# Graph hops of a two-layer model: four buffers, updates one chunk later, factors spread in two rounded halves, x1 in whole 128-row transfers

### What does this kernel compute?

```python
def _graph_gcn(x, row, col, gw, gb, n_nodes):
    deg = jax.ops.segment_sum(jnp.ones(row.shape[0], x.dtype), col, num_segments=n_nodes)
    dis = jnp.maximum(deg, 1.0) ** (-0.5)
    norm = dis[row] * dis[col]
    x_i = x[col]
    x_j = x[row]
    alpha = jnp.tanh(x_i @ gw[:x.shape[1]] + x_j @ gw[x.shape[1]:] + gb)
    msg = norm[:, None] * alpha * x_j
    return jax.ops.segment_sum(msg, col, num_segments=n_nodes)
...
x1 = emotions_feat @ W1 + b1
gnn_out = x1
for kk in range(NUM_K):            # 4 hops
    gnn_out = gnn_out + _graph_gcn(gnn_out, row, col, gate_w[kk], gate_b[kk], n_nodes)
```

### What was edited?

It touches `graph_layer` alone. `ah` and `al` get four buffers. VectorE's update of the finished half, and the dots, are made one chunk step later (`LATE`). The target factors are rounded to a high and a low part of type float32r, both are spread on diagonals, and two products per bank in float32r take the place of one in float32; the row spread comes before chunk 8 instead of chunk 7, and ScalarE's copy of it behind the last chunk's `ah` instead of ahead of that of chunk 8. x1 is loaded in nine transfers of 128 rows and a last one of 112 and 13 rows (before: each chunk in two transfers of 112 and 13 rows), `gb` ahead of them, and VectorE begins on nine of the ten chunks.

```diff
 
 def graph_layer(nc, tag, g, cnt, dram):
 
-    HOPS, HALF, RING = 4, TC // 2, 3
+    HOPS, HALF, RING, LATE = 4, TC // 2, 4, 2
     HWID = (HALF * TP, HALF * TP)
     K, T = range(HOPS), range(TC)
+    ABW = -(-HALF * TP // 4) * 2
     with Phase(nc, tag) as p:
         steps = [(k, h, c) for k in K for h in range(2) for c in T]
         nth = {step: n for n, step in enumerate(steps)}
         halves = [(k, h) for k in K for h in range(2)]
         ld, consts = p.raises("ld", ["gb"], 16), p.raises("consts", ["zero", "one", "ident"])
-        x1s = p.raises("x1", T, 32)
+        x1s, x1_last = p.raises("x1", T[:-1], 16), p.raises("x1_last", ["g"], 32)
         counted, degrees, rdegrees, root = (p.raises(n, [n]) for n in ("counted", "degrees", "rdegrees", "root"))
         bias_ready = p.raises("bias_ready", ["first"] + [(k, n) for k in K for n in (1, 0)])
         diag_ready = p.raises("diag_ready", ["first"] + [(k, n) for k in K for n in (1, 0)])
@@ -1435,7 +1436,8 @@
         ident, ones = p.sb("ident", [P, P]), p.sb("ones", [P, P])
         deg, rdeg, dis, z = (p.sb(n, [P, TC]) for n in ("deg", "rdeg", "dis", "z"))
         ga, gs, gsb = p.sb("ga", [P, TC]), p.sb("gs", [P, TC]), p.sb("gsb", [P, TC])
-        diag = p.sb("diag", [P, TC, TP])
+        diag, ones_r = p.sb("diag", [P, 2, 2, 2 * ABW], F32R), p.sb("ones_r", [P, P], F32R)
+        gah, gal = p.sb("gah", [P, TC], F32R), p.sb("gal", [P, TC], F32R)
         ab = p.sb("ab", [P, TM])
         th = p.sb("th", [P, 2, HALF * TP])
         af = p.sb("af", [P, 4, HALF * TP])
@@ -1443,15 +1445,16 @@
         bank = p.banks(8)
         block = p.block()
         BANKS = ((0, 1, 2, 3, 4), (5, 6, 7, 0, 1))
-        AB, ABW = ((2, 3), (5, 6)), -(-HALF * TP // 2)
+        AB = (2, 3), (5, 6)
         cols = lambda h: slice(h * HALF * TP, h * HALF * TP + HWID[h])
 
         @block.sync
         def _(e):
             e.dma_start(flat(gw[:]), dram["gate_w"][0:1].broadcast_to([P, 2 * NH])).then_inc(gld.sem, 16)
-            for c in T:
-                move(e, g[:, c], dram["x1"][nodes(c)], x1s.sem)
             e.dma_start(gb[:], dram["gate_b"].broadcast_to([P, HOPS])).then_inc(ld.sem, 16)
+            for c in T[:-1]:
+                e.dma_start(g[:, c], dram["x1"][c * TP:c * TP + P]).then_inc(x1s.sem, 16)
+            move(e, g[:, TC - 1], dram["x1"][nodes(TC - 1)], x1_last.sem)
             for k in K[1:]:
                 e.wait_ge(*diag_ready[k - 1, 1])
                 e.dma_start(flat(gw[:]), dram["gate_w"][k:k + 1].broadcast_to([P, 2 * NH])).then_inc(gld.sem, 16)
@@ -1468,6 +1471,8 @@
             e.memset(ga[:], 0.0)
             e.memset(gs[:], 0.0).then_inc(consts.sem)
             e.memset(ones[:], 1.0)
+            e.memset(ones_r[:].bitcast(F32), 1.0)
+            e.memset(diag[:, :, :, HALF * TP:2 * ABW].bitcast(F32), 0.0)
             e.memset(ab[:, N:TM], 0.0)
             identity(e, ident, consts)
 
@@ -1483,8 +1488,9 @@
 
                 e.wait_ge(*diag_ready[name])
                 for n, b in enumerate(AB[h]):
-                    at, w = h * HALF * TP + n * ABW, min(ABW, HALF * TP - n * ABW)
-                    m = e.matmul(bank[b][:, 0:w], ones[:], flat(diag[:])[:, at:at + w], start=True, stop=True)
+                    cut = slice(n * ABW, (n + 1) * ABW)
+                    e.matmul(bank[b][:, 0:ABW], ones_r[:], diag[:, 1, h, cut], start=True, stop=False)
+                    m = e.matmul(bank[b][:, 0:ABW], ones_r[:], diag[:, 0, h, cut], start=False, stop=True)
                 m.then_inc(ab_done.sem)
 
             spread_row(0, "first")
@@ -1502,7 +1508,7 @@
                             elif k:
                                 e.wait_ge(*rest_out[k - 1, 1])
                                 e.wait_ge(*ab_out[k - 1, 0])
-                        if c == TC - 3:
+                        if c == TC - 2:
                             if (k, h) in rest_out.value:
                                 e.wait_ge(*rest_out[k, h])
                             spread_row(1 - h, (k, 1 - h))
@@ -1551,8 +1557,6 @@
                                 if (k, s) == (0, 0):
                                     e.wait_ge(*scales["dis"])
                                 e.activation(gh[0:r, s], g[0:r, s], ACT.Copy, scale=dis[0:r, s:s + 1]).then_inc(g_high.sem)
-                            if s == TC - 1:
-                                copy_row(1 - h, (k, 1 - h))
                         if s >= 1:
                             c = s - 1
                             r, n = TP, nth[k, h, c]
@@ -1562,6 +1566,7 @@
                                 e.wait_ge(*a_done[steps[n - RING]])
                             e.activation(ah[0:r, b, 0:HWID[h]], af[0:r, (c + 2 * h) % 4, 0:HWID[h]],
                                          ACT.Copy).then_inc(a_high.sem)
+                    copy_row(1 - h, (k, 1 - h))
 
         @block.vector
         def _(e):
@@ -1574,7 +1579,7 @@
             e.drain()
             e.tensor_tensor(ab[0:TP, 0:N], half[0:TP, 0], half[0:TP, 4], ALU.add).then_inc(counted.sem)
             e.wait_ge(*consts["zero"])
-            e.wait_ge(*x1s[TC - 1])
+            e.wait_ge(*x1s[TC - 2])
             e.wait_ge(*ld["gb"])
             e.drain()
 
@@ -1585,10 +1590,20 @@
                     e.tensor_tensor_reduce(dump[0:r, c % HALF], g[0:r, c], gw[0:r, w],
                                            1.0, 0.0, ALU.mult, ALU.add, out[0:r, c:c + 1])
 
-            def spread(first, last):
-                n = last - first
-                return e.tensor_tensor(diag[:, first:last], ident[:, 0:TP].unsqueeze(1).broadcast_to([P, n, TP]),
-                                       ga[:, first:last].unsqueeze(2).broadcast_to([P, n, TP]), ALU.mult)
+            def halve(o):
+                cut = slice(o * HALF, (o + 1) * HALF)
+                e.tensor_copy(gah[:, cut], ga[:, cut])
+                e.drain()
+                e.tensor_tensor(gal[:, cut], ga[:, cut], gah[:, cut].bitcast(F32), ALU.subtract)
+                e.drain()
+
+            def spread(o):
+                cut = slice(o * HALF, (o + 1) * HALF)
+                for n, t in enumerate((gah, gal)):
+                    i = e.tensor_tensor(diag[:, n, o, 0:HALF * TP].rearrange("p (c n) -> p c n", n=TP),
+                                        ident[:, 0:TP].unsqueeze(1).broadcast_to([P, HALF, TP]),
+                                        t[:, cut].bitcast(F32).unsqueeze(2).broadcast_to([P, HALF, TP]), ALU.mult)
+                return i
 
             def bias(h, k):
                 cut = slice(h * HALF, (h + 1) * HALF)
@@ -1608,23 +1623,27 @@
             def aside(s, h, o, k, half):
 
                 first = o * HALF
-                if s == 1:
+                if s == LATE:
                     if half in rest_out.value:
                         update(o, rest[o]).then_inc(rest_out.sem)
                         e.drain()
+                elif s == LATE + 1:
                     dots(gs, 1, first, first + 2)
-                elif s == 2:
+                elif s == LATE + 2:
                     dots(gs, 1, first + 2, first + HALF)
                     e.drain()
                     if o == 1:
                         bias(o, k).then_inc(bias_ready.sem)
-                elif 4 <= s <= 6:
-                    dots(ga, 0, first + 2 * (s - 4), min(first + 2 * (s - 3), first + HALF))
-                    if o == 0 and s == 6:
-                        bias(o, k).then_inc(bias_ready.sem)
-                elif s == 7:
-                    e.drain()
-                    spread(first, first + HALF).then_inc(diag_ready.sem)
+                elif LATE + 3 <= s <= LATE + 5:
+                    d = first + 2 * (s - LATE - 3)
+                    dots(ga, 0, d, min(d + 2, first + HALF))
+                    if s == LATE + 5:
+                        if o == 0:
+                            bias(o, k).then_inc(bias_ready.sem)
+                        e.drain()
+                        halve(o)
+                elif s == LATE + 6:
+                    spread(o).then_inc(diag_ready.sem)
 
             e.wait_ge(*gld[0])
             dots(gs, 1, 0, HALF)
@@ -1633,8 +1652,10 @@
             dots(ga, 0, 0, HALF)
             e.wait_ge(*consts["ident"])
             e.drain()
-            spread(0, HALF).then_inc(diag_ready.sem)
+            halve(0)
+            spread(0).then_inc(diag_ready.sem)
             e.memset(deg[:], 1.0)
+            e.wait_ge(*x1_last["g"])
             e.wait_ge(*degrees["degrees"])
             e.drain()
             e.tensor_scalar(deg[0:TP], bank[7][0:TP, 0:TC], 1.0, None, ALU.max)
```

### What did one profiled run look like?

The page is one execution under the profiler, slowest core; times in us unless marked ns, Lnnn a source line. Parts: engine busy times, 40 slices in busy tenths (PEclk is TensorE's granted clock), DMA queues, the critical chain, the costliest instruction groups (busy, mean ns, idle before and its releaser), DMA issues. The chain is left out here.

```text
span 2668.2 us, 33684 instructions
## 1 busy us (share of the span) xinstructions
PE 2269.4 (85%) x12654; PEld 2008.3 (75%) x12654; DVE 1619.5 (61%) x2648; ACT 1019.5 (38%) x1616; POOL 251.5 (9%) x257
## 2 busy tenths in 40 slices
PE   1679999995995999956299999994979999989798
PEld 1669989995884777746178888883769999978697
DVE  8865555756866667646289999984743333335522
ACT  1512222223763444411288888882112222222110
POOL 0357750000000000000200000001100000000000
PEclk9899999997996999975599999996989999989999
DMA  0252111113432000034744554415421121124314
GB/s 15 88 176 52 41 38 38 43 39 134 129 126 61 1 8 8 19 132 164 289 168 151 213 176 172 150 45 196 163 89 36 38 70 36 41 102 136 114 54 131
DMA packets 104302, 258.98 MB, mean 97 GB/s; under 512 B 17221, under 2 KB 44220, under 8 KB 104137
## 3 DMA queue, kind: packets, MB, share of 16 engines
q1 hardware_dynamic: 93320, 235.82, 25.4%
q0 software_dynamic: 10816, 20.99, 2.8%
HBM read 291.63 MB, written 84.49 MB: 141 GB/s over the span
## 5 line engine op out<-in xcount | busy, mean ns | idle before, releaser
L2029 DVE TENSOR_TENSOR ex_wl<-ex_raw,ex_wh 128x1024 fp32r<-128x1024 f32 x324 | 375.6, 1218 | 58.1 <-ACT ex_wh L2096 57.2
L2096 ACT ACTIVATE ex_wh<-ex_raw 128x1024 fp32r<-128x1024 f32 x324 | 329.0, 1058 | 92.4 <-DMA ex_raw<-in_experts 58.2
L1362 DVE TENSOR_TENSOR m_kvf<-m_bank,m_bkv 128x256 f32<-128x256 f32 (+1 forms) x160 | 67.9, 425 | 232.6 <-PE m_bank L1267 222.6
L1031 POOL DMA_INDIRECT scratch_slots<-pay,idx x160 | 197.5, 1235 | 57.4 <-issue 57.4
L1517 PE MATMUL gl_bank<-gl_gh,gl_al 125*125 125x512 f32 x400 | 166.4, 416 | 27.4 <-DVE gl_al L1670 27.4
L1267 PE MATMUL m_bank<-m_w_lo,xh 128*128 128x256 f32 (+1 forms) x1280 | 178.3, 281 | 0.0
L1267 PE MATMUL m_bank<-m_w_hi,xh 128*128 128x256 f32 (+1 forms) x1280 | 177.4, 281 | 0.3 <-issue 0.2
L1267 PE MATMUL m_bank<-m_w_hi,xl 128*128 128x256 f32 (+1 forms) x1280 | 177.2, 280 | 0.0
L1267 PEld LDWEIGHTS m_bank<-m_w_lo,xh 128*128 128x128 f32 (+1 forms) x1280 | 163.9, 186 | 0.2
L1519 PE MATMUL gl_bank<-gl_gh,gl_ah 125*125 125x512 f32 x400 | 163.0, 407 | 0.0
L1518 PE MATMUL gl_bank<-gl_gl,gl_ah 125*125 125x512 f32 x400 | 162.6, 407 | 0.0
(11 more groups left out here) (400 smaller groups left out, 5186.8 us busy)
## 6 DMA issues: line engine op xcount, KB each, us to landing
ex_raw<-in_experts SPq DMA_DIRECT2D x324, 512.0 KB
m_w_raw<-in_qkv SPq DMA_DIRECT2D x48, 512.0 KB
ex_xr<-scratch_seats SPq DMA_DIRECT2D x27, 512.0 KB, 3.6
scratch_served<-ex_y SPq DMA_DIRECT2D x27, 512.0 KB, 2.6
scratch_at<-m_ats SPq DMA_DIRECT2D x48, 209.0 KB, 1.9
o_ar<-scratch_at SPq DMA_DIRECT2D x18, 512.0 KB
o_xr<-scratch_res SPq DMA_DIRECT2D x18, 512.0 KB
scratch_res<-o_xr SPq DMA_DIRECT2D x18, 512.0 KB
```

The costliest lines, as they stand in the source:

```text
L1031: e.indirect_dma_start(dram["slot_rows"], bass.IndirectOffsetOnAxis(idx[:, k:k + 1].bitcast(U32), 0), pay[:, k, :], None).then_inc(scat.se ...
L1362: e.tensor_tensor(f, bank[KVB + s % 3][0:r, 0:W2], bkv[0:r], ALU.add)
L2029: return e.tensor_tensor(wl[:, n % RING], raw[:, unit[1]], wh[:, n % RING].bitcast(F32), ALU.subtract)
L2096: e.activation(wh[:, n % RING], raw[:, unit[1]], ACT.Copy).then_inc(high.sem)
```

### What were the times without the change?

| what | value |
|---|---|
| time, median of 3 runs | 2680.4 us (2670.74 to 2682.92) |
| profiled execution: its own time | 2669.95 us |
| profiled execution: span | 2668.2 us |
| TensorE busy, whole span | 2269.4 us (85%) |
| VectorE busy, whole span | 1619.5 us (61%) |
| ScalarE busy, whole span | 1019.5 us (38%) |
| granted TensorE clock, mean | 0.926 |
| first hop product starts | 840.56 us |
| last hop product starts (first term) | 1164.5 us |

### What did the forecast say?

TensorE was taken to set the pace inside the graph stage; waits 22, slow products 11, spread 4 and start 3 us sum to 40 us, of which new small waits may take back 3 us: 2643 us, range 2626 to 2661 us.

### Faster or slower?

New time over old: 0.9843, so faster.

The changed kernel takes 2633.65 us (median of 4 runs, 2629.18 to 2639.86) against 2675.57 us (4 runs, 2670.56 to 2682.92) before: ratio 0.9843, 95% interval 0.9807 to 0.9879, about 42 us or 1.6% faster. The profiled executions differ by 34.5 us (spans 2668.2 and 2633.7 us).

What follows compares the result with a forecast made beforehand.

Steps and rivals of the forecast that it cites:

- TensorE's waits: Graph stage, seven boundaries between halves: TensorE's waits on al of the next chunk should vanish, 22 us.
- new small waits: Waits that the change might newly create; they may take back 3 us of the 40 us sum.
- The slow products: Products behind each boundary wait, about eight, 0.2 us too long each, should go with the waits: some 11 us more.
- The spread: Row spread in the graph stage: from 1.22 us to perhaps 0.7 us, nine times, 4 us.
- The start: Start of graph stage: VectorE begins 4 us sooner, less 1.3 us for halving and a second 0.81 us spread: 3 us.
- The opposite outcome: Late row copy or VectorE falling behind costs 5 us more at each of eight halves, 2720 us; chance of slower 0.03.

### Why the prediction came out, and where it missed

**The main cause.** The kernel became faster (2675.57 to 2633.65 us, ratio 0.9843) because VectorE no longer updates g for the finished half before it has made the second chunk's `al` of the next half. Before, when the old half's last product was done, TensorE had one chunk of products in hand, 3.5 us, while VectorE needed 6.9 us to the end of the second `al` (919.73 to 926.67 us: 3.4 us of updates, 1.2 us of two dots, 2.2 us of the chunk's own operands); TensorE stood 3.5 us. Now TensorE enters the boundary with two chunks of products, 7 us of work, against 3.4 us of updates and the 2 us of the next chunk's operands. Shown from both sides: that shift alone (updates and the dots behind them one step later), made in the kernel before, cut the hops from 324.5 to 293.0 us (2646.0 us in all); with the updates put back at step 1 in the changed kernel, all seven waits were back, 13.6 us, and the hops were 15.4 us longer (2649.5 us). With three buffers in place of four the changed kernel had the same hops (288.0 us against 288.6; 2636.5 us in all), so the fourth buffer is not the cause.

**TensorE's waits: forecast 22 us away.** Right. They fell from 22.1 to 2.4 us. The forecast let new small waits take back 3 us; 2.4 us came. Their maker is a detail that the forecast did not name: the dots of the source factors come two steps later (in steps 3 and 4 where they were in steps 1 and 2), and so does the bias made of them (`gsb`). ScalarE's timeline in the changed kernel:

```profile
924.04 0.82 ACT L1554 ACTIVATE gl_th<-gl_ab,gl_gsb 125x625 f32<-125x625 f32 x1 [6.19 <-DVE gl_gsb L1610]
```

ScalarE stands until `gsb` is there, VectorE then stands 0.95 us for the tanh, and TensorE 0.68 us for `al`. It happens only in the first half of a hop, where ScalarE needs that bias for its sixth chunk.

**The slow products: forecast 11 us.** Right: they took 15.2 us beyond the usual 0.231 us each before, 3.3 us after, 11.9 us less. Before, behind each of the seven waits (2.9 to 3.6 us) seven to eight products followed each other every 0.43 us and then again every 0.23 us; the granted clock of the 40 us stretches was 0.96, and is 1.00 now. TensorE alone in the kernel before, in the slow products behind one wait (length, busy us, clock, DMA share, GB/s):

```profile
927.60:930.90 3.30, 3.30 (x10) 0.50 0.03 5
```

The clock stood at the lower of its two levels there, after TensorE had stood for 3.53 us. The Trainium skill, "TensorE: Matmul & The Clock Gate", Part 1, tells of two clock levels, 1.2 and 2.4 GHz, with 426.7 and 215.7 ns from start to start at 512 columns. The slow spacing here agrees (0.427 us); the fast one is 0.231 us in this kernel, 7% above that figure, and the measurement decides.

**The spread: forecast 4 us.** The sum came out (8.5 to 4.6 us for eight spreads inside the hops, 3.8 us less by the unrounded sums), though not by the durations that the forecast read. A duration of 1.22 us for four pipelined matmuls is not what they cost. The two products behind the old spread, which starts at 908.00 us:

```profile
908.82 0.63 PE L1517 MATMUL gl_bank<-gl_gh,gl_al 125*125 125x512 f32 x1
909.29 0.39 PE L1518 MATMUL gl_bank<-gl_gl,gl_ah 125*125 125x512 f32 x1
```

From start to start the old spread held the engine 0.82 us, and the second product came 0.24 us later than the usual 0.231 us behind the first; the new spread holds the engine 0.58 us.

**The start: forecast 3 us, measured none. This step failed.** It was put as VectorE beginning 4 us sooner, with gb early and half as many issues, less 1.3 us for halving and a second spread. The second half of it holds about: from VectorE's first dot to the first hop product it was 15.2 us before and is 16.4 us now. The first half does not: the first dot comes 12.6 us behind the stage's first load instead of 13.6 us. In the old trace the wait ended with gb, which was issued behind x1; with gb ahead, the new trace names x1 itself as the releaser, so taking gb out of the way left the wait for x1's bytes. With the old loads put back the first hop product came 30.3 us behind the first load, with the new ones 29.0 us, in the kernel before 28.8 us: a gain of 1.2 us and a cost of about as much cancel.

**Sum.** Forecast 40 us less 3 us; the two traces show 35.9 us in the hops and -0.2 us at the start, 35.7 us. The missed start (3 us) was for the most part made up by waits, slow products and the rest, each a little over its forecast; that the sum came within 1.3 us of the traces is in part luck. The time forecast, 2643 us, stands 9 us above the median of 2633.65 us, and the range given (2626 to 2661 us) holds it. About 5 us of the 9 are the starting point: 2680.4 us, the median of three runs, where four runs have 2675.57 us. The other 5 us, a median that fell by 42 us and not by 37, are found in no term of the sum: runs of one kernel lie up to 20 us apart (2626 to 2647 us with three buffers), and in the six traces the graph stage begins at 805 to 817 us, while its hops repeat within 1 us wherever the hops are built alike. The opposite outcome that was named (2720 us, by a row copy that comes too late for `al` of chunk 0, or a VectorE that falls behind) did not show: with the row copy one chunk later `al` of chunk 0 was still ready, and no boundary waited for it.

Not tried: the later row copy and the two-part spread each alone. Their share is read from the traces, not from runs of their own; nor were the updates moved with the dots left where they were.

### What carries over to other kernels?

Where one engine both finishes the old phase and feeds the new one, count how many units of work the consumer has in hand at the moment when the feeder turns to the old phase; one more unit fed first can be worth a whole stall at each boundary; a further buffer did nothing for these stalls while the order stayed. Weigh pipelined matmuls by the distance between starts, not by their durations. When a wait is released by the last small transfer of a queue, look at the bytes ahead of it before counting on its reordering.

### What did the runs show of the hardware?

- A wait of TensorE did not always bring slow products, the ones at a granted clock of 0.50. Behind all seven waits of 2.9 to 3.6 us in the kernel before they came (1.8 us lost each time). In the changed kernel with the updates back at step 1, behind the four waits of 1.6 us they did not, and behind those of 2.28 to 2.29 us they came twice out of three times. So a wait of 3.5 us cost 5.3 us, one of 1.6 us little more than itself.
- x1 in whole 128-row transfers, once under way, moved at 394 to 408 GB/s (stretches of 2 us, three traces), in pairs of 112 and 13 rows at 275 to 306 GB/s (three traces). The gain at the first dot was only 1.0 us all the same. In a stretch of 2 us that begins 1 to 2 us behind the stage's first load the whole transfers, with gb ahead of them, moved 124 to 134 GB/s, the pairs, with gb behind them, 215 to 257 GB/s. Whether the slow beginning comes from gb's place ahead of x1 was not tried.
